# Four of sixteen scan states with their operands exchanged, and the small work of two layer norms moved, in a selective-scan block on 8 cores

## The chip, the cores and the metric

The kernel runs as one program on all 8 cores of a Trainium2 chip. Each core computes 2 of the 16 images, and the cores exchange nothing. The metric is the device time of the slowest core in microseconds (us). Before the change three runs took 1968.10, 1974.92 and 1983.97 us, median 1974.92 us.

Engines are called by the names of the profile: PE is TensorE, PEld its weight loads, DVE is VectorE, ACT is ScalarE, POOL is GpSimd, SP is SyncE (here only a queue that starts transfers), ACTq the transfers that ACT's queue starts.

## The reference, cut to what matters

```
h  = silu(dwconv3x3(conv1x1(x, fc1)))              # 128 -> 256 channels, 64 x 64 tokens
xi, z = split(conv1x1(h, in_proj)); xi = silu(xi)
for k in (forward, backward):                      # two directions over the 4096 tokens
    dt, B, C = x_proj[k] @ xi                      # 16 + 16 + 16 rows
    dt = softplus(dt_proj[k] @ dt + b)             # 256 channels
    for n in range(16):                            # states
        h_n[t] = h_n[t-1] * exp(dt[t] * A[n]) + dt[t] * xi[t] * B[n][t]
        y[t]  += h_n[t] * C[n][t]
y = y0 + y1 + D * xi
y = layernorm(y, eps=1e-6) * silu(z)               # norm 1, over the 256 channels of a token
y = layernorm(conv1x1(y, out_proj), eps=1e-6)      # norm 2
out = conv1x1(y, fc2) + x
```

Everything is float32.

## The kernel before, in words

Channels lie on the 128 partitions in two halves `a`; tokens are cut into windows of 512. One **step** is one window of one direction of one image: 2 images x 2 directions x 8 windows = 32 steps, here numbered 0 to 31. Steps 0 to 7 and 16 to 23 run forward (`k == 0`), steps 8 to 15 and 24 to 31 backward (`k == 1`). Each engine has its own program, an in-order list written by hand: a step is cut into 16 **slots** `n`, one per state, and semaphores join the engines.

For a plain state `n`:

- ACT computes the decay exp(dt * A) into a buffer of a ring of 4 in SBUF (`decays`, L931, two halves). In slot `n` it issues the decay of state `n + 2`.
- DVE multiplies dtx (in PSUM) by the row of B into `u_bank` (PSUM; `make_u`, L1203, two halves), then scans each half (L1210). It does both multiplications before both scans.
- POOL multiplies the scanned h by the row of C (`hc`, L1335, both halves in one instruction). PE transposes hc into PSUM and adds it to y there (`add_y`, L514), three slots later.

For an **exchanged** state (`SWAPPED = (4, 7, 10)`) the two operands change places: POOL computes u into the ring buffer where the decay would lie (L1316), issued in its program right after `hc` of state `n - 3`, and ACT computes the decay into `u_bank` (`swapped_decays`, L951). DVE then only scans. Because `u_bank` is still read by the scans of state `n - 1`, `swapped_decays` first waits for them (`h1` and `h`, one wait per half), and ACT's whole queue waits with it. It stands in ACT's slot `n - 1`, after that slot's `decays` and `keep_carry`.

Besides the states, ACT's list holds per step:

- slot 0: the two SiLUs of a finished projection (`silu_xi_z`, L858) between two table loads (L1059, L1061), in steps 1 to 21 (where `st.finish` is set). PE's first product of slot 1 (`low_ranks`, L546) reuses the bank that holds this xi and waits for the SiLU of xi. PE's additions of the last states of the step before stand behind it.
- slot 1: `keep_carry` copies the last column of states 14 and 15 of the step before (L945), after `decays` of state 3. The scan of state 2 overwrites that ring buffer and waits for the copy. The later copies stand in the odd slots: slot 5 frees the buffer for scan 6, slot 7 for scan 8, slot 13 for scan 14. Then `copy_low`.
- slot 2: the y copy out of PSUM (L1075 in forward, L959 in backward steps) once PE has added all states of the step before.
- slots 3 and 5: `copy_o` (L977), the two halves of the output projection that PE makes in its slots 2 to 5. Slots 3, 4, 5: dt for the next step, ending with two passes over 1024 elements (`dt_softplus`, L920, L922).
- slot 7 and slots 5, 12 or 13: more SiLUs between table loads where a unit of the front part runs. Steps 0 to 5 run two units (`early` and `late`), steps 6 to 20 one (`late`), later steps none.
- even slots: `load_bc`, the transfer that brings two states' rows of B and C (L899).

The norms run one and two windows behind the scan (`post1`: norm 1; `post2`: norm 2), in the backward steps from their second and third window, and in steps 16 and 17. DVE takes norm 1's statistics (L1180, four `bn_stats`) after scan 4 and its moments (L1188) before scan 5, norm 2's both before scan 7; it sets `var_eps` to epsilon with a memset and adds the variance (`norm_var`, L1194). POOL raises to the power -1/2 (L1284), negates the mean (L1287) and multiplies both (L1289). ACT normalizes (`normalize`, L992, four instructions): norm 1 in slot 8, norm 2 in slot 9.

## Time and profile before

The page is of one profiled execution: 1969.61 us, with a span of 1967.8 us on its slowest core (core 4), 5.3 us below the median of the three runs.

| | busy us | share of the span |
|---|---|---|
| DVE | 1764.2 | 90% |
| POOL | 1657.6 | 84% |
| PE | 1470.5 | 75% |
| ACT | 1269.3 | 65% |

The eight cores' spans lie between 1952.4 and 1967.8 us. The mean granted TensorE clock is 0.774 to 0.794 of full speed. Busy shares say who could be the bound. What a change is worth is read from the lists of single instructions with their idle time.

### The profile page before, as it was taken

What the parts mean: (1) busy time and instruction counts of PE and PEld (TensorE: products, weight loads), DVE (VectorE), ACT (ScalarE), POOL (GpSimd) and SP (SyncE); (2) the same over time, 40 slices, a digit from 0 to 9 for tenths busy, and PEclk for the clock granted to TensorE, in tenths of its full rate; (3) what the DMA queues carried; (4) which work ended last, traced back from release to release, by engine and by line L of the source; (5) the groups of instructions that cost most, each with busy time, mean ns of one, the idle gap of its engine ahead of it and who ended that gap; (6) DMA issues with size and microseconds to landing.
All of it is one profiled execution on the core that took longest, in us unless ns stands there. A gap on an engine that the chain in (4) does not pass through costs nothing.

```text
span 1967.8 us, 22693 instructions; the slowest of 8 cores (1952.4 to 1967.8 us)
## 1 busy us (share of the span) xinstructions
PE 1470.5 (75%) x7012; PEld 1113.8 (57%) x7012; DVE 1764.2 (90%) x2192; ACT 1269.3 (65%) x2117; POOL 1657.6 (84%) x868
## 2 busy tenths in 40 slices
PE   6889888897777778878798877765566666766665
PEld 5566666675555556655577655554344444544553
DVE  1089999889999999999999999999999999999991
ACT  1377777776667777677677666665555666656652
POOL 0188898888989998988999888999998989998982
PEclk9877787787888888888777777786766677877776
DMA  3455556555554545455565565544445445544430
GB/s 84 137 168 177 162 188 206 180 177 191 184 189 174 174 170 183 166 189 173 174 199 174 172 208 178 178 170 174 178 168 182 175 152 179 184 164 168 171 129 32
DMA packets 116957, 333.56 MB, mean 170 GB/s; under 512 B 48134, under 2 KB 65872, under 8 KB 84068
## 3 DMA queue, kind: packets, MB, share of 16 engines
q10 hardware_dynamic: 38912, 270.55, 39.0%
q1 hardware_dynamic: 77924, 61.56, 11.6%
q8 instruction: 55, 0.90, 0.2%
q14 instruction: 66, 0.54, 0.1%
HBM read 309.01 MB, written 23.07 MB: 169 GB/s over the span
## 4 chain that ended last, share of the span: by engine, by line
DVE 25%; PE 21%; issue 20%; POOL 18%; ACT 10%; DMA 4%; ACTq 1%; SPq 1%; DVEq 0%; POOLq 0%
DVE h L1210 18%; POOL hc L1335 14%; DVE u_bank L1203 7%; PE y_bank L514 4%; PE post_bank L524 3%; PE pre_bank L556 2%; PE u_bank L524 2%; PE post_bank L609 2%; PE pre_bank L546 2%; DMA dt_b<-in_dt_b 2%; POOL decay L1316 2%; ACT decay L931 1%; ACT u_bank L951 1%; ACT o L992 1%; POOL dt L1304 1%
## 5 line engine op out<-in xcount | busy, mean ns | idle before, releaser
L1335 POOL TENSOR_TENSOR hc<-h,bc_rows 128x1024 f32<-128x1024 f32 x512 | 1203.8, 2361 | 155.4 <-DVE h L1210 147.2
L1210 DVE TENSOR_TENSOR_SCAN h<-decay,carry,u_bank 128x512 f32<-128x512 f32 x728 | 888.6, 1262 | 6.8 <-ACT carry L945 6.6
L514 PE MATMUL y_bank<-ident,hc 128*128 128x128 f32 x4096 | 662.4, 319 | 195.5 <-POOL hc L1335 175.6
L514 PEld LDWEIGHTS y_bank<-ident,hc 128*128 128x128 f32 x4096 | 571.8, 165 | 359.7 <-POOL hc L1335 243.8
L931 ACT ACTIVATE decay<-dt,A 128x512 f32<-128x512 f32 x832 | 550.4, 713 | 70.3 <-DVE h L1210 67.4
L1203 DVE TENSOR_TENSOR u_bank<-dtx_bank,bc_rows 128x512 f32<-128x512 f32 x832 | 529.4, 682 | 58.9 <-ACT dtx_bank L905 57.9
L951 ACT ACTIVATE u_bank<-dt,A 128x512 f32<-128x512 f32 x192 | 130.3, 686 | 225.8 <-DVE h L1210 225.7
L1210 DVE TENSOR_TENSOR_SCAN h<-u_bank,carry,decay 128x512 f32<-128x512 f32 x168 | 205.0, 1261 | 50.0 <-issue 44.0
L1316 POOL TENSOR_TENSOR decay<-dtx,bc_rows 128x1024 f32<-128x1024 f32 x96 | 226.7, 2362 | 22.7 <-DMA bc_rows<-bc_scratch 22.7
L556 PE MATMUL pre_bank<-low_rows,dt_w 16*128 16x512 f32 x128 | 97.5, 851 | 99.0 <-ACT dt_lin L914 98.3
L546 PE MATMUL pre_bank<-xi,low_w 128*48 128x512 f32 x128 | 101.4, 939 | 90.4 <-ACT xi_out L858 50.1
L1304 POOL TENSOR_TENSOR dt<-dt_exp,dt_lin 128x512 f32<-128x512 f32 x64 | 81.6, 1276 | 90.1 <-ACT dt_exp L922 90.1
L524 PE MATMUL pre_bank<-x_halo,conv_w 128*128 128x256 f32 x540 | 145.3, 414 | 0.8 <-DMA x_halo<-in_x 0.8
L524 PE MATMUL post_bank<-x_halo,conv_w 128*128 128x256 f32 x432 | 122.6, 439 | 4.2 <-ACT xi_out L858 4.2
L1210 DVE TENSOR_TENSOR_SCAN h<-decay,u_bank 128x512 f32<-128x512 f32 x104 | 120.7, 1203 | 2.5 <-ACT carry L945 2.0
L524 PEld LDWEIGHTS pre_bank<-x_halo,conv_w 128*128 128x128 f32 x540 | 107.5, 210 | 15.4 <-DMA x_halo<-in_x 1.2
L524 PEld LDWEIGHTS post_bank<-x_halo,conv_w 128*128 128x128 f32 x432 | 92.2, 223 | 21.0 <-issue 7.3
L546 PEld LDWEIGHTS pre_bank<-xi,low_w 128*48 128x48 f32 x128 | 18.5, 170 | 135.5 <-issue 70.3
L556 PEld LDWEIGHTS pre_bank<-low_rows,dt_w 16*128 16x128 f32 x128 | 23.9, 232 | 116.0 <-ACT dt_lin L914 106.4
L1312 POOL TENSOR_TENSOR dtx<-dt,xi 128x512 f32<-128x512 f32 x64 | 81.9, 1281 | 0.0
L609 PE MATMUL post_bank<-out_w,gated 128*128 128x256 f32 x232 | 74.0, 454 | 4.4 <-ACT o L977 4.4
L514 PE MATMUL post_bank<-ident,o 128*128 128x128 f32 x116 | 29.0, 400 | 63.7 <-ACT o L992 63.7
(122 smaller groups left out, 1538.5 us busy)
## 6 DMA issues: line engine op xcount, KB each, us to landing
bc_rows<-bc_scratch ACTq DMA_DIRECT2D x256, 1024.0 KB, 5.2
xi<-xi_scratch SPq DMA_DIRECT2D x32, 512.0 KB, 5.6
xi_scratch<-xi_out SPq DMA_DIRECT2D x32, 256.0 KB, 3.3
z_scratch<-z_out SPq DMA_DIRECT2D x32, 256.0 KB, 4.3
z_in<-z_scratch SPq DMA_DIRECT2D x16, 512.0 KB, 5.1
x_in<-in_x SPq DMA_DIRECT2D x16, 256.0 KB, 5.7
out<-result SPq DMA_DIRECT2D x16, 256.0 KB, 2.7
x_halo<-in_x SPq DMA_DIRECT2D x28, 128.0 KB, 7.8
```

The costliest lines, as they stand in the source:

```text
L514: return mm(out, in_, ident[:, :], is_transpose=True, start=start, stop=True, skip_group_check=True)
L524: last = mm(out, conv_w[:, tap, a * P:(a + 1) * P], x_halo[par][:, dy:dy + ROWS, dx:dx + W], start=(tap == 0), stop=False)
L546: last = mm(pre_bank[0:LOW, :], low_w[:, c, :], xi[par][:, c, :], start=(c == 0), stop=(c == HALVES - 1))
L556: mm(pre_bank[:, :], dt_w[:, a * P:(a + 1) * P], low_rows[0:RANK, :], start=True, stop=True).then_inc(s_dtp, 1)
L609: mm(out, gated[:, c, j * P:(j + 1) * P], out_w[:, c, :], start=(c == 0), stop=False)
L931: last = run(decay[:, n % RING, a, :], dt[s % 2][:, a, :], ACT.Exp, scale=A[:, s // WINS % DIRS, a, n:n + 1])
L951: run(u_bank[a][:, :], dt[s % 2][:, a, :], ACT.Exp, scale=A[:, s // WINS % DIRS, a, n:n + 1]).then_inc(s_sdecay, 1)
L1203: V.tensor_tensor(u_bank[a][:, :], dtx_bank[a][:, :], bc_rows[:, n % C_RING, 0, :], ALU.mult).then_inc(done, 1)
L1210: V.tensor_tensor_scan(h[:, n % RING, a, way], rows[0], rows[1], 0.0 if st.fresh else carry[:, n, a:a + 1], ALU.mult, ALU.add).then_inc(do ...
L1304: G.tensor_tensor(dt[par][:, a, :], dt_exp[:, a, :], dt_lin[:, a, :], ALU.add).then_inc(s_dt, 1)
L1316: G.tensor_tensor(decay[:, n % RING, :, :], dtx[:, :, :], bc_rows[:, n % C_RING, 0, :].rearrange("p (a n) -> p a n", a=1).broadcast_to((P, ...
L1335: G.tensor_tensor(hc[:, n % RING, :, :], h[:, n % RING, :, :], bc_rows[:, n % C_RING, 1, :].rearrange("p (a n) -> p a n", a=1).broadcast_t ...
```

## The change

A step now exchanges four states. Each is given with the POOL slot after which POOL makes its u; a slot above the state is one of the step before. Steps with an early unit (0 to 5) use `EXCHANGED_EARLY`: states 1, 4, 10, 12. All others use `EXCHANGED`: states 1, 4, 7, 10. State 1's `swapped_decays` stands in ACT's slot 0, ahead of the SiLU block. In the even slots `load_bc` now goes ahead of `swapped_decays`. Norm 2's statistics go from before scan 7 to before scan 6, norm 1's from after scan 4 to before scan 8. DVE's memset and addition for epsilon, and POOL's negation, become two small ACT instructions (`moments_out`). Norm 1's power goes from POOL's slot 5 to slot 10, its `normalize` from ACT's slot 8 to slot 12, where it stands ahead of the late SiLU.

```diff
-SWAPPED = (4, 7, 10)
+EXCHANGED_EARLY = ((1, 13), (4, 0), (10, 7), (12, 8))
+EXCHANGED = ((1, 13), (4, 0), (7, 3), (10, 7))
+def exchanged(s):
+    return EXCHANGED if UNITS[s][0] is None else EXCHANGED_EARLY
+def is_swapped(s, n):
+    return any(n == state for state, _ in exchanged(s))
+def made_after(s, n):
+    here = [(s, state) for state, slot in exchanged(s) if slot == n and slot < state]
+    if s + 1 < IMAGES * STEPS:
+        here += [(s + 1, state) for state, slot in exchanged(s + 1) if slot == n and slot > state]
+    return here
...
@@ scalar
+            def moments_out(i, p):
+                act.wait_ge(s_mom[i], BLOCKS * (p + 1))
+                wait(act, s_shift[i], p)
+                run(var_eps[i][:, :], moments[i][:, :, 1], ACT.Identity, bias=eps[:, 0:1]).then_inc(s_ve[i], 1)
+                run(negated[i][:, :], moments[i][:, :, 0], ACT.Copy, scale=-1.0).then_inc(s_neg[i], 1)
...
                     if n + 2 < STATES:
-                        if n + 2 not in SWAPPED:
+                        if not is_swapped(s, n + 2):
                             decays(s, n + 2)
-                    elif not st.last:
+                    elif not st.last and not is_swapped(s + 1, n + 2 - STATES):
                         decays(s + 1, n + 2 - STATES)
                     if n % 2 == 1:
                         keep_carry(st, n)
-                    if n + 1 in SWAPPED:
-                        swapped_decays(s, n + 1)
                     if n % 2 == 0:
                         m = n // 2 + 2
                         if m < STATES // 2:
                             load_bc(s, par, m)
                         elif not st.last:
                             load_bc(s + 1, nxt, m - STATES // 2)
+                    if is_swapped(s, n + 1):
+                        swapped_decays(s, n + 1)
                     if n == 0 and st.finish is not None:
...
                     if st.post2:
+                        if n == 8:
+                            moments_out(1, st.p2)
                         if n == 9:
                             normalize(1, o, st.p2)
...
-                    if st.post1 and n == 8:
+                    if st.post1 and n == 10:
+                        moments_out(0, st.p1)
+                    if st.post1 and n == 12:
                         normalize(0, yt, st.p1)
...
@@ vector
             def norm_moments(i, p):
                 dve.wait_ge(s_stat[i], BLOCKS * (p + 1))
-                wait(dve, s_shift[i], p)
-                V.memset(var_eps[i][:, :], EPS).then_inc(s_ve[i], 1)
+                wait(dve, s_neg[i], p)
                 for j in range(BLOCKS):
                     V.bn_aggr(moments[i][:, j, :], stats[i][:, j, :]).then_inc(s_mom[i], 1)
-            def norm_var(i, p):
-                ...
...
                     if st.post2:
-                        if n == 7:
+                        if n == 6:
                             dve.wait_ge(s_o, 2 * st.p2 + 2)
                             norm_stats(1, o, st.p2)
                             norm_moments(1, st.p2)
                     if st.post1:
-                        if n == 5:
+                        if n == 8:
+                            dve.wait_ge(s_yt, st.p1 + 1)
+                            norm_stats(0, yt, st.p1)
                             norm_moments(0, st.p1)
...
@@ gpsimd
             def inverse_root(i, p):
-                pool.wait_ge(s_ve[i], 2 * p + 2)
+                pool.wait_ge(s_ve[i], p + 1)
+                wait(pool, s_norm[i], p)
                 G.tensor_tensor(rstd[i][:, :], var_eps[i][:, :], minus_half[:, :], ALU.pow).then_inc(s_rstd[i], 1)
-                wait(pool, s_norm[i], p)
+                pool.wait_ge(s_neg[i], p + 1)
                 pool.wait_ge(s_rstd[i], p + 1)
-                G.tensor_tensor(var_eps[i][:, :], moments[i][:, :, 0], minus_one[:, :], ALU.mult).then_inc(s_neg[i], 1)
-                pool.wait_ge(s_neg[i], p + 1)
-                G.tensor_tensor(shift[i][:, :], var_eps[i][:, :], rstd[i][:, :], ALU.mult).then_inc(s_shift[i], 1)
+                G.tensor_tensor(shift[i][:, :], negated[i][:, :], rstd[i][:, :], ALU.mult).then_inc(s_shift[i], 1)
...
-                    if n + 3 in SWAPPED:
-                        make_u(st, n + 3)
-                    if st.post1 and n == 5:
-                        inverse_root(0, st.p1)
+                    for s1, n1 in made_after(st.s, n):
+                        make_u(s1, n1)
                     if st.post2 and n == 7:
                         inverse_root(1, st.p2)
+                    if st.post1 and n == 10:
+                        inverse_root(0, st.p1)
```

## Rows read from the trace of the kernel before

**Rows 1.** The page's costliest groups: line, engine, what, count | busy, mean ns | idle before, releaser.
```profile
L1335 POOL TENSOR_TENSOR hc<-h,bc_rows 128x1024 f32<-128x1024 f32 x512 | 1203.8, 2361 | 155.4 <-DVE h L1210 147.2
L1210 DVE TENSOR_TENSOR_SCAN h<-decay,carry,u_bank 128x512 f32<-128x512 f32 x728 | 888.6, 1262 | 6.8 <-ACT carry L945 6.6
L1203 DVE TENSOR_TENSOR u_bank<-dtx_bank,bc_rows 128x512 f32<-128x512 f32 x832 | 529.4, 682 | 58.9 <-ACT dtx_bank L905 57.9
L1316 POOL TENSOR_TENSOR decay<-dtx,bc_rows 128x1024 f32<-128x1024 f32 x96 | 226.7, 2362 | 22.7 <-DMA bc_rows<-bc_scratch 22.7
```

**Rows 2.** Waits of the whole span: who waited for whom, us in total, times, longest.
```profile
ACT u_bank L951 <- DVE h L1210: 225.7, 133, 4.6
DVE h L1210 <- issue: 53.4, 20, 6.4
DVE h L1210 <- ACT carry L945: 13.2, 9, 2.5
```

**Rows 3.** Timeline of DVE, step 11: start, us, what, [idle before, releaser].
```profile
720.44 2.44 DVE L1210 TENSOR_TENSOR_SCAN h<-decay,carry,u_bank 128x512 f32<-128x512 f32 x2
...
727.51 2.44 DVE L1210 TENSOR_TENSOR_SCAN h<-decay,carry,u_bank 128x512 f32<-128x512 f32 x2
...
733.41 2.43 DVE L1210 TENSOR_TENSOR_SCAN h<-u_bank,carry,decay 128x512 f32<-128x512 f32 x2
735.76 1.38 DVE L1180 BATCH_NORM_STATS2 stats<-yt 128x6 f32<-128x256 f32 x4
...
740.88 0.77 DVE L1194 TENSOR_TENSOR var_eps<-var_eps,moments 128x4 f32<-128x4 f32 x1
...
745.25 1.41 DVE L1180 BATCH_NORM_STATS2 stats<-o 128x6 f32<-128x256 f32 x4
...
749.15 2.46 DVE L1210 TENSOR_TENSOR_SCAN h<-u_bank,carry,decay 128x512 f32<-128x512 f32 x2 [2.08 <-issue]
751.53 0.14 DVE L1194 TENSOR_TENSOR var_eps<-var_eps,moments 128x4 f32<-128x4 f32 x1
...
752.78 2.44 DVE L1210 TENSOR_TENSOR_SCAN h<-decay,carry,u_bank 128x512 f32<-128x512 f32 x2
...
774.40 2.45 DVE L1210 TENSOR_TENSOR_SCAN h<-decay,carry,u_bank 128x512 f32<-128x512 f32 x2 [1.49 <-ACT carry L945]
```

**Rows 4.** Timeline of ACT, the same step 11.
```profile
719.40 1.28 ACT L1059 ACT_TABLE_LOAD   x1
...
723.58 1.34 ACT L931 ACTIVATE decay<-dt,A 128x512 f32<-128x512 f32 x2
724.82 0.18 ACT L945 COPY carry<-h 128x4 f32<-128x4 f32 x1
...
732.36 0.69 ACT L951 ACTIVATE u_bank<-dt,A 128x512 f32<-128x512 f32 x1 [3.15 <-DVE h L1210]
733.53 0.69 ACT L951 ACTIVATE u_bank<-dt,A 128x512 f32<-128x512 f32 x1 [0.48 <-DVE h L1210]
...
744.63 0.59 ACT L977 COPY o<-post_bank 128x512 f32<-128x512 f32 x1 [4.00 <-PE post_bank L610]
...
750.93 2.08 ACT L992 ACTIVATE yt<-yt,shift,rstd 128x256 f32<-128x256 f32 x4
```

**Rows 5.** Timeline of ACT, step 2, an early step.
```profile
212.13 1.28 ACT L1059 ACT_TABLE_LOAD   x1
...
222.85 1.01 ACT L1075 COPY y<-y_bank 128x1024 f32<-128x1024 f32 x1 [4.30 <-PE y_bank L514]
...
225.53 0.69 ACT L951 ACTIVATE u_bank<-dt,A 128x512 f32<-128x512 f32 x1 [0.35 <-DVE h L1210]
```

**Rows 6.** Timeline of DVE: first scans of steps 2, 6 and 9.
```profile
213.61 2.45 DVE L1210 TENSOR_TENSOR_SCAN h<-decay,carry,u_bank 128x512 f32<-128x512 f32 x2
...
444.85 1.27 DVE L1210 TENSOR_TENSOR_SCAN h<-decay,carry,u_bank 128x512 f32<-128x512 f32 x1
...
605.28 2.44 DVE L1210 TENSOR_TENSOR_SCAN h<-decay,carry,u_bank 128x512 f32<-128x512 f32 x2
```

More of the change, by code:

```diff
@@ L159, in carries_for @@
     return carries_before(s) + (n // 2 + 1 if s % WINS < WINS - 1 else 0)
+def exchanged(s):
[7 more added lines that the diff above has]
+    return here
 def swapped_before(count):
     s, n = divmod(count, STATES)
-    return s * len(SWAPPED) + sum(m < n for m in SWAPPED)
+    return sum(len(exchanged(t)) for t in range(s)) + (sum(state < n for state, _ in exchanged(s)) if n else 0)
 def plain_before(count):
@@ L261, in build @@
         var_eps = [sb(f"var_eps{i}", [P, BLOCKS]) for i in range(2)]
+        negated = [sb(f"negated{i}", [P, BLOCKS]) for i in range(2)]
         rstd = [sb(f"rstd{i}", [P, BLOCKS]) for i in range(2)]
@@ L1033, in _ @@
                 fill_dtx(0, a)
-            decays(0, 0)
-            decays(0, 1)
+            for n in (0, 1):
+                if not is_swapped(0, n):
+                    decays(0, n)
             def step(st):
@@ L1125, in _ @@
             copy_o(end - 2, 1, pre_bank)
+            moments_out(0, end - 1)
             normalize(0, yt, end - 1)
@@ L1133, in _ @@
                     finish_out(end - 2)
+                moments_out(1, p)
                 normalize(1, o, p)
@@ L1184, in norm_moments @@
                 dve.wait_ge(s_stat[i], BLOCKS * (p + 1))
-                wait(dve, s_shift[i], p)
-                V.memset(var_eps[i][:, :], EPS).then_inc(s_ve[i], 1)
+                wait(dve, s_neg[i], p)
                 for j in range(BLOCKS):
                     V.bn_aggr(moments[i][:, j, :], stats[i][:, j, :]).then_inc(s_mom[i], 1)
-            def norm_var(i, p):
-                dve.wait_ge(s_ve[i], 2 * p + 1)
-                dve.wait_ge(s_mom[i], BLOCKS * (p + 1))
-                V.tensor_tensor(var_eps[i][:, :], var_eps[i][:, :], moments[i][:, :, 1], ALU.add).then_inc(s_ve[i], 1)
             def step(st):
@@ L1219, in step @@
                         dve.wait_ge(s_bc[n // 2 % C_PAIRS], 16 * (2 * s + n // C_RING + 1))
-                    if n not in SWAPPED:
+                    if not is_swapped(s, n):
                         wait(dve, s_h1, count)
@@ L1268, in _ @@
             norm_moments(0, end - 1)
-            norm_var(0, end - 1)
             for p in (end - 2, end - 1):
@@ L1273, in _ @@
                 norm_moments(1, p)
-                norm_var(1, p)
         @block.gpsimd
@@ L1324, in _ @@
                 dt_times_x(0, 0, a)
+            for n, slot in exchanged(0):
+                if slot > n:
+                    make_u(0, n)
             def step(st):
```

24 lines of the change are left out of this document (8 added, 16 removed).

## The prediction

> **What bounds the kernel now.** I read the page first: DVE is busy 90% and POOL 84% of the span, so these two are near their limit. Its groups give prices: a plain state costs DVE two products and two scans, an exchanged state two scans, and POOL 2.36 us for one u [rows 1]. Next the waits. ACT stands 225.7 us for DVE ahead of exchanged decays, DVE stands 53.4 us with no releaser named and 13.2 us for the carry copies of ACT [rows 2]. Then DVE's timeline of one step. From scan 0 to scan 2 it takes 7.07 us, so 3.54 us for a plain state, and the exchanged state 4 takes 2.35 us [rows 3]. A step without waits is 13 x 3.54 + 3 x 2.36 = 53.1 us, which steps 20 to 22 reach. The others are longer. From scan 0 of step 2 to that of step 6 there are 231.2 us, 57.8 a step; steps 6 to 8 take 53.5 each [rows 6]; steps 10 to 13 take 60.5 to 61.3 and steps 26 to 30 58.2 to 59.8. So DVE's work is the bound, plus waits that come from ACT's list: ACT is 65% busy, but in order. In what follows T is the start of a step's scan 0.
>
> **The floor.** One more exchange saves 3.54 - 2.36 = 1.18 us a step, 38 us over 32 steps, wherever ACT and POOL keep up. POOL's side: 20 large products x 2.36 and four halves for dt x 1.28 are 52.3 us, with gates, powers and shifts in the norm steps about 57. That fits the steps below, and DVE waits for POOL only if a u comes late. The u of state 10 is made after hc of state 7, ends about 5 us behind scan 7 and is wanted 7 us behind it.
>
> **The hold in slot 0.** State 1's exchanged decays wait for the scans of state 0, and now stand ahead of the SiLU block. For state 4 the second half starts 0.12 us after the scans of state 3 end (733.53 against 733.41) and takes 0.69 us [rows 3, 4]. So in slot 0 it starts at T + 2.5, and the first table load starts at T + 3.2; before, it started at T - 1.04 in step 11 [rows 4]. From that load to the carry copy of slot 1 ACT needs 724.82 - 719.40 = 5.42 us, all of it its own work. The copy therefore ends at T + 8.8. Scan 2 waits for it and starts at T + 8.85; before it started at T + 7.07, without the hold it would be T + 5.9. Two states on, scan 4 starts at 8.85 + 3.54 + 2.36 = T + 14.75, against T + 12.97 before [rows 3]. The exchange that should give 1.18 us costs **1.8 us** in each step with a SiLU block and a carry. Steps 6, 7, 19, 20, 21: +8.9, less 1.5 for rows of B that state 10 waited for and that `load_bc` now asks for earlier (22.7 us of POOL's idle time are this wait, mostly hidden [rows 1]). Step 8 needs no carry; there the y copy decides: +0.6. In steps 14, 15 and 18 the xi window lands so late that slot 1 starts behind T + 8 anyway: 0. Sum for the steps without norms: **+8.0**. Steps 22 to 24 have no SiLU block and get the 1.18, plus their waits at state 10: **-5.0**.
>
> **Early steps.** Here the y copy comes late: at T + 9.24, 10.7 us behind the table load, because PE's `low_ranks` waits for the SiLU of xi and two additions and a piece of convolution follow [rows 5, 6]. The block moves by 4.7 us and all of this with it: y copy at T + 13.9, the decays of state 5 and the carry 2.25 us, exchanged decay of state 4 at T + 16.2 (before T + 11.9 [rows 5]), scan 4 at T + 16.9 instead of 12.97. What goes is the stall of 3.4 to 6.4 us ahead of the exchanged state 7, which is plain now (most of DVE's 53.4 us [rows 2]). What is late next: slot 5's carry, which scan 6 waits for, stands behind the decays of 7 (T + 25.2, scan 6 would be ready at 24.0), slot 7's carry puts scan 8 at T + 33.5 (before 30.8), and after the SiLUs of slot 7 the exchanged decay of 10 puts scan 10 at T + 39.8 (before 36.7). State 12 gives back 1.18. Steps 1 to 5: +2.0 each, **+10**. Step 0 has no block: it loses most of its stall, **-4**.
>
> **Norm steps.** In step 11 norm 2's half o lands at 745.2, which is 11.8 us after scan 4 starts: ACT's dt, PE's dt and out projections, then the copy for which ACT idled 4.00 us [rows 3, 4]. This chain starts at the exchanged decay of state 4 and doesn't get shorter. Scan 7 starts 4.0 us behind it (softplus, decays of 8, exchanged decay of 7). So from scan 4 to scan 7 is given by ACT and PE, 15.7 us. Before, norm 1's statistics and moments (1.3 + 0.3 us), the small add and norm 2's statistics lay inside this wait and cost nothing. After, norm 2's statistics at state 6 wait 4.7 us for o, and then 1.67 + 2.36 us bring scan 7 to the same place. Norm 1's statistics, ahead of scan 8 now, have no such cover: **+1.6**, less DVE's removed add, 0.14 us.
>
> `normalize` of norm 1 takes 2.0 us [rows 4]. In slot 8 it was hidden. In slot 12 it stands ahead of the late SiLU with its two table loads, the decays of 15 and slot 13's carry, and scan 14 already waits 1.49 us for that carry [rows 3]. So **+2.0** in steps 10 to 14 and 16, none in 26 to 31, which have no late unit, and 1.0 in step 15, where there was slack. If that cover were whole, it would be 0.
>
> Sums: step 9: 1.8 + 1.6 - 0.3 = 3.1. Steps 10 to 13: 1.8 + 1.5 + 2.0 = 5.3, 21.2 together. Steps 14, 15: 2.7 (the 0.9 that the ends of ACT's chain give back taken off) and 2.6. Step 16: 5.3, step 17: 1.3. **+36.2**. Steps 25 to 31 have no SiLU block: -1.18 + 1.6 - 0.3 = +0.1 for 25, +0.4 each for 26 to 30, and -2.0 for the last, which has no dt to make: **+0.1**.
>
> The new ACT instructions, two a norm, have no row. The nearest is the carry copy of 4 columns, 0.18 us [rows 4], the far end a half copy, 0.59 us. I take 0.2 each: at slots 8 and 10 ACT then waits for DVE or PE anyway; at the far end, and uncovered, 4 x 0.4 us in 14 norm steps would add 22. POOL loses 0.25 us a norm; it waits for DVE there, so 0.
>
> The small add of DVE takes 0.77 us where POOL is inside a product and 0.14 us where it is not [rows 3]. The Trainium skill (SBUF — State Buffer, the section on SBUF's two separate sides) says that a DVE instruction with two SBUF inputs and a POOL instruction that reads SBUF shut each other out for a whole instruction; by that the removed adds would give up to 0.6 us each, some 7 us, and the trace agrees with the mechanism. In the sum it is 0, as this add stands inside the wait for o.
>
> **Sum.** -4 + 10 + 8.0 - 5.0 + 36.2 + 0.1 = +45.3 us. On the profiled execution, 1969.6, that is 2015, 2.0% above the median of the runs, 1974.9. The end of the kernel (norms after the last scan) changes by less than 1.
>
> **Rivals.** (1) *The exchange pays*, chance 0.15: slower is wrong if scan 2 doesn't wait for the carry and the statistics still lie in waits. Then 38 us go, and of the stalls ahead of state 7 some 24: 1908 at best, with half of it 1939. For it speaks that DVE is 90% busy and ACT 65%; against it that ACT's 5.42 us behind the table load are contiguous work [rows 4]. It decides at T + 5.9: a carry copy before that pays. (2) *Only the hold costs*, 0.13: o comes earlier since DVE and PE queue differently, or the late SiLU finds slack, and +33 us of the norm steps fall away: 1982, no change that can be told. (3) *POOL is late*, 0.08: its list grows by 2.36 us a step; with gate and power behind it, u of 10 or hc delays DVE by 1 to 2 us in the 14 norm steps, on top of the forecast: 2029 to 2043. Before, POOL waited 147.2 us for DVE [rows 1], which speaks against. (4) The forecast, 0.64, 2000 to 2030. Also possible inside it is that PE, idle 4.7 us longer ahead of `low_ranks`, runs at a lower granted clock.
>
> **Numbers.** Likeliest 2015. The range goes from 1978, which takes in rival 2, to 2035: the small ACT instructions at their far end, or POOL's first 1 us. Left out are rival 1 and most of rival 3. A change under 1%, 20 us, can't be told from none. Faster 0.15, same 0.13, slower 0.72.
>
> **What would show it.** Right: in steps with a SiLU block the first table load 3.2 us behind scan 0, DVE idle about 2.9 us ahead of scan 2 for ACT's carry, scan 4 at T + 14.75 and in steps 1 to 5 near T + 17; DVE waiting 4 to 5 us for o ahead of norm 2's statistics; `bn_stats` of yt ahead of scan 8 with nothing hidden; scan 14 waiting 3 to 4 us in steps 10 to 13; steps 22 to 24 near 52 us. Wrong: steps 6 to 13 shorter than before, or DVE waits whose releaser is POOL's u.

## The result, and the profile after

The changed kernel takes 1998.68 us, the median of 4 runs (1998.05 to 2001.24). The kernel before, run beside it, takes 1971.51 us. The ratio is **1.0133**, with a 95% interval of 1.0079 to 1.0187: slower by 0.8 to 1.9%. The profiled execution took 1998.05 us, with a span of 1996.2 us on core 5; the span before was 1967.8 us, so 28.4 us are to be found.

First where they are. A step's length is the time from its scan 0 to the next step's, taken from DVE's timeline as the median of the eight cores, in us for all steps of a class. Step 31 is taken up to its last scan.

| Steps | Before | After | Difference | Forecast |
| --- | --- | --- | --- | --- |
| 0 | 57.7 | 52.9 | -4.8 | -4 |
| 1 to 5 | 287.4 | 290.1 | +2.7 | +10 |
| 6, 7, 8, 18 to 21 | 374.0 | 383.8 | +9.8 | +8.0 |
| 22 to 24 | 159.2 | 155.3 | -3.9 | -5.0 |
| 9 | 54.7 | 57.9 | +3.2 | +3.1 |
| 10 to 14, 16 | 358.0 | 377.4 | +19.4 | +29.2 |
| 15, 17 | 119.3 | 121.8 | +2.5 | +3.9 |
| 25 to 30 | 347.5 | 351.7 | +4.2 | +2.1 |
| 31 | 54.8 | 52.9 | -1.9 | -2.0 |

The signs are those of the forecast. The two large misses are the early steps and the norm steps. The differences add up to 31.2 us, as medians of eight cores, where 28.4 lie between the two slowest cores. Steps 1 to 5 vary most from execution to execution: two later runs of the kernel before, with edits that don't touch them (`b_before_ahead`, `e_filled`), took 281.1 and 283.9 us there. The classes 0, 6 to 8 with 18 to 21, and 22 to 24, which `e_filled` leaves alone as well, agree within 0.3 us.

The page's groups of the kernel after, as in [rows 1]:

```profile
L1358 POOL TENSOR_TENSOR hc<-h,bc_rows 128x1024 f32<-128x1024 f32 x512 | 1202.3, 2359 | 111.7 <-DVE h L1239 108.0
L1239 DVE TENSOR_TENSOR_SCAN h<-decay,carry,u_bank 128x512 f32<-128x512 f32 x672 | 819.8, 1261 | 72.8 <-ACT carry L967 72.7
L1232 DVE TENSOR_TENSOR u_bank<-dtx_bank,bc_rows 128x512 f32<-128x512 f32 x768 | 487.6, 680 | 58.3 <-ACT dtx_bank L927 57.8
L1336 POOL TENSOR_TENSOR decay<-dtx,bc_rows 128x1024 f32<-128x1024 f32 x128 | 302.0, 2359 | 29.7 <-DMA bc_rows<-bc_scratch 28.1
```

The exchange did what it says: 64 fewer products on DVE (832 to 768), 32 more on POOL (96 to 128), at the same price of one. DVE is busy 1720.1 us, 86% where it was 90%. It got less work, and idles more. The waits say for what:

```profile
ACT u_bank L973 <- DVE h L1239: 311.4, 191, 6.3
DVE h L1239 <- ACT carry L967: 100.2, 40, 5.6
DVE stats L1216 <- ACT o L999: 52.2, 12, 17.9
DVE h L1239 <- issue: 6.8, 13, 1.5
```

Against [rows 2], ACT waits 86 us more for DVE ahead of exchanged decays, and DVE's wait for the carry went from 13.2 to 100.2 us. The stall ahead of the exchanged state 7, which stood as "issue", went from 53.4 to 6.8. Of the 52.2 us for o, 17.9 stand at the end, in step 31.

DVE's timeline of step 11 after, on core 5, beside [rows 3]; T is 728.11:

```profile
728.11 2.44 DVE L1239 TENSOR_TENSOR_SCAN h<-decay,carry,u_bank 128x512 f32<-128x512 f32 x2
...
737.02 2.45 DVE L1239 TENSOR_TENSOR_SCAN h<-decay,carry,u_bank 128x512 f32<-128x512 f32 x2 [2.94 <-ACT carry L967]
...
742.93 2.43 DVE L1239 TENSOR_TENSOR_SCAN h<-u_bank,carry,decay 128x512 f32<-128x512 f32 x2
...
751.14 1.41 DVE L1216 BATCH_NORM_STATS2 stats<-o 128x6 f32<-128x256 f32 x4 [1.05 <-ACT o L999]
...
755.22 2.43 DVE L1239 TENSOR_TENSOR_SCAN h<-u_bank,carry,decay 128x512 f32<-128x512 f32 x2
...
758.75 1.39 DVE L1216 BATCH_NORM_STATS2 stats<-yt 128x6 f32<-128x256 f32 x4
...
760.47 2.42 DVE L1239 TENSOR_TENSOR_SCAN h<-decay,carry,u_bank 128x512 f32<-128x512 f32 x2
...
782.89 2.45 DVE L1239 TENSOR_TENSOR_SCAN h<-decay,carry,u_bank 128x512 f32<-128x512 f32 x2 [2.31 <-ACT carry L967]
```

Scan 2 waits 2.94 us for the carry and starts at T + 8.91, scan 4 at T + 14.82. The statistics of o wait 1.05 us, where 4.7 were forecast. From scan 7 to scan 8 it is 5.25 us, of which 1.7 are norm 1's statistics, uncovered. Scan 14 waits 2.31 us.

ACT's timeline of the same step, beside [rows 4]:

```profile
730.58 0.69 ACT L973 ACTIVATE u_bank<-dt,A 128x512 f32<-128x512 f32 x1 [0.48 <-DVE h L1239]
731.29 1.28 ACT L1089 ACT_TABLE_LOAD   x1
...
736.71 0.18 ACT L967 COPY carry<-h 128x4 f32<-128x4 f32 x1
...
750.51 0.59 ACT L999 COPY o<-post_bank 128x512 f32<-128x512 f32 x1 [1.32 <-PE post_bank L632]
...
757.27 0.29 ACT L1013 ACTIVATE var_eps<-moments,eps 128x4 f32<-128x4 f32 x1
757.47 0.19 ACT L1014 ACTIVATE negated<-moments 128x4 f32<-128x4 f32 x1
...
775.47 2.07 ACT L1021 ACTIVATE yt<-yt,shift,rstd 128x256 f32<-128x256 f32 x4
777.56 1.28 ACT L1145 ACT_TABLE_LOAD   x1
```

State 1's decays end, the table load starts at T + 3.18, and the carry copy that scan 2 needs is the last of 5.6 us of ACT's own work. Half o ends at 751.10, 8.2 us behind scan 4; before it was 11.8. And `normalize` of norm 1 stands right ahead of the late SiLU's table load. The two small ACT instructions cost 0.29 and 0.19 us.

### The profile page after: what moved, and what is told of

Its sections match the earlier page's. It is cut to its first block, busy times and chain, and to the rows that moved or that the text cites. A ratio compares the mean times of both kernels' runs of the same rounds, so it can differ in the third digit from the quotient of the medians.

```text
span 1996.2 us, 22781 instructions; the slowest of 8 cores (1977.8 to 1996.2 us)
## 1 busy us (share of the span) xinstructions
PE 1422.8 (71%) x7012; PEld 1068.2 (54%) x7012; DVE 1720.1 (86%) x2064; ACT 1281.5 (64%) x2181; POOL 1722.6 (86%) x868
## 4 chain that ended last, share of the span: by engine, by line
POOL 30%; issue 22%; PE 15%; DVE 13%; ACT 13%; DMA 4%; ACTq 1%; SPq 1%; DVEq 0%; POOLq 0%
POOL hc L1358 21%; DVE h L1239 10%; POOL decay L1336 5%; PE y_bank L536 4%; DVE u_bank L1232 3%; PE pre_bank L568 3%; ACT decay L953 3%; DMA dt_b<-in_dt_b 2%; POOL dtx L1331 2%; PE u_bank L546 2%; PE post_bank L546 2%; ACT u_bank L973 2%; POOL dt L1323 1%; ACT L1089 1%; POOL rstd L1305 1%
## 5 line engine op out<-in xcount | busy, mean ns | idle before, releaser
L1358 POOL TENSOR_TENSOR hc<-h,bc_rows 128x1024 f32<-128x1024 f32 x512 | 1202.3, 2359 | 111.7 <-DVE h L1239 108.0
L1239 DVE TENSOR_TENSOR_SCAN h<-decay,carry,u_bank 128x512 f32<-128x512 f32 x672 | 819.8, 1261 | 72.8 <-ACT carry L967 72.7
L536 PE MATMUL y_bank<-ident,hc 128*128 128x128 f32 x4096 | 639.0, 310 | 232.1 <-POOL hc L1358 211.7
L536 PEld LDWEIGHTS y_bank<-ident,hc 128*128 128x128 f32 x4096 | 547.3, 161 | 396.5 <-POOL hc L1358 283.2
L1232 DVE TENSOR_TENSOR u_bank<-dtx_bank,bc_rows 128x512 f32<-128x512 f32 x768 | 487.6, 680 | 58.3 <-ACT dtx_bank L927 57.8
L953 ACT ACTIVATE decay<-dt,A 128x512 f32<-128x512 f32 x768 | 507.5, 712 | 23.2 <-DVE h L1239 18.8
L973 ACT ACTIVATE u_bank<-dt,A 128x512 f32<-128x512 f32 x256 | 175.2, 689 | 311.8 <-DVE h L1239 311.4
L1336 POOL TENSOR_TENSOR decay<-dtx,bc_rows 128x1024 f32<-128x1024 f32 x128 | 302.0, 2359 | 29.7 <-DMA bc_rows<-bc_scratch 28.1
L1239 DVE TENSOR_TENSOR_SCAN h<-u_bank,carry,decay 128x512 f32<-128x512 f32 x224 | 272.9, 1259 | 20.2 <-ACT carry L967 14.7
L546 PE MATMUL post_bank<-x_halo,conv_w 128*128 128x256 f32 x432 | 111.2, 406 | 10.6 <-ACT xi_out L880 10.6
L927 ACT COPY dtx_bank<-dtx 128x512 f32<-128x512 f32 x64 | 37.1, 589 | 91.4 <-DVE u_bank L1232 64.5
L559 PE MATMUL pre_bank<-hidden,in_w 128*128 128x256 f32 x216 | 67.5, 468 | 12.7 <-ACT hidden L888 12.7
```

What stands on the lines that cost most here:

```text
L536: return mm(out, in_, ident[:, :], is_transpose=True, start=start, stop=True, skip_group_check=True)
L546: last = mm(out, conv_w[:, tap, a * P:(a + 1) * P], x_halo[par][:, dy:dy + ROWS, dx:dx + W], start=(tap == 0), stop=False)
L953: last = run(decay[:, n % RING, a, :], dt[s % 2][:, a, :], ACT.Exp, scale=A[:, s // WINS % DIRS, a, n:n + 1])
L973: run(u_bank[a][:, :], dt[s % 2][:, a, :], ACT.Exp, scale=A[:, s // WINS % DIRS, a, n:n + 1]).then_inc(s_sdecay, 1)
L1232: V.tensor_tensor(u_bank[a][:, :], dtx_bank[a][:, :], bc_rows[:, n % C_RING, 0, :], ALU.mult).then_inc(done, 1)
L1239: V.tensor_tensor_scan(h[:, n % RING, a, way], rows[0], rows[1], 0.0 if st.fresh else carry[:, n, a:a + 1], ALU.mult, ALU.add).then_inc(do ...
```

## The experiments

All ratios are to the kernel before, run beside each.

**Only three exchanged states** (`a_three`): the rest of the change alone.

```diff
-EXCHANGED_EARLY = ((1, 13), (4, 0), (10, 7), (12, 8))
-EXCHANGED = ((1, 13), (4, 0), (7, 3), (10, 7))
+EXCHANGED_EARLY = ((4, 0), (10, 7), (12, 8))
+EXCHANGED = ((4, 0), (7, 3), (10, 7))
```

> The changed kernel with state 1 no longer exchanged: states 4, 7, 10 (early steps 4, 10, 12), all else as changed. Theory (the hold in slot 0 costs what the exchange saves): scan 4 goes back from T + 14.83 to T + 12.97 in steps 6, 7, 9 to 15 and 19 to 21, and from T + 17.1 to T + 12.97 in steps 1 to 5. Steps 6, 7, 19 to 21 win 1.9 us each (about 10), steps 1 to 5 about 3 each (15), steps 22 to 31 lose 1.18 each (12), step 0 loses 1.2. In the norm steps 10 to 15 PE stands idle again ahead of its second dt projection and o lands 11 to 12 us after scan 4 instead of 8, which takes back the 1.9 us and up to 1.8 more each (0 to 11). Sum 1985 to 1996 us. Rival (the exchange pays by itself and only the norms cost): every step loses 1.18 us, 2030 us or more. Rival (o does not depend on it): 1985.

1980.62 us, ratio 1.0106 (1.0039 to 1.0173), 4 us under the range that was expected. Steps 1 to 5 take 267.0 us, 20.4 under the kernel before: with states 10 and 12 exchanged in place of 7 and 10, and rows of B asked for earlier, nothing stalls. State 1 costs all of that again: 23.1 us between this run and the kernel after, where 15 were expected. Steps 6 to 8 and 18 to 21 fall from 383.8 to 371.4 us, a hold of 1.8 each. Where no SiLU block stands, state 1's exchange pays: without it steps 22 to 24 take 3.6 us more and steps 25 to 30 take 10.8 more (362.5 in place of 351.7). The steps 10 to 14 and 16 stay at 377.9: without the hold scan 4 starts at T + 12.97 again, but scan 4 to scan 8 takes 19.5 us in steps 10 to 13 where it takes 18.3 in the kernel after. So the hold is partly hidden there by what it moves.

**Only the exchange** (`a_norms_back`): the kernel before with the change's `exchanged`, `is_swapped`, `made_after` and where they are used; the norms stay as before.

```diff
-SWAPPED = (4, 7, 10)
+EXCHANGED_EARLY = ((1, 13), (4, 0), (10, 7), (12, 8))
+EXCHANGED = ((1, 13), (4, 0), (7, 3), (10, 7))
```

> The exchange part of the change alone (four states, rows ahead of the decays in PSUM); the norms as before: statistics at states 4, 5 and 7, epsilon by DVE, power in slots 5 and 7, normalize of norm 1 in slot 8. Theory (norm 1's statistics and its normalize lost their cover): in steps 10 to 14 and 16 scan 14 waits 2 us less for the carry and scan 8 comes about 0.5 us earlier, in steps 9 and 25 to 31 the statistics are hidden again, 1.6 us each. 26 us less than the changed kernel: 1973 us, so the exchange alone is worth nothing. Rival (the norms' moves are neutral and the exchange costs it all): 1996 to 2000 us. Rival (the exchange pays once the norms are out of its way): 1960 us or less.

1988.46 us, ratio 1.0118 (1.0089 to 1.0146), where 1973 was expected: a miss. The steps 10 to 14 and 16 did come down by 15.1 us against the kernel after, to 362.3, so the moved norm work costs that much there. But the steps 26 to 30 went to 302.3 us and step 31 to 58.4, above either kernel. DVE's and POOL's timelines of step 28 in this run show what holds them:

```profile
1714.07 0.06 DVE L1208 MEMSET var_eps<- 128x4 f32 x1
...
1716.61 5.63 DVE L1216 TENSOR_TENSOR var_eps<-var_eps,moments 128x4 f32<-128x4 f32 x1
1722.16 1.28 DVE L1225 TENSOR_TENSOR u_bank<-dtx_bank,bc_rows 128x512 f32<-128x512 f32 x2
...
1715.21 2.35 POOL L1339 TENSOR_TENSOR decay<-dtx,bc_rows 128x1024 f32<-128x1024 f32 x1
1717.53 4.69 POOL L1361 TENSOR_TENSOR hc<-h,bc_rows 128x1024 f32<-128x1024 f32 x2
1722.32 1.02 POOL L1306 TENSOR_TENSOR rstd<-var_eps,minus_half 128x4 f32<-128x4 f32 x1
```

The addition of epsilon, 0.14 and 0.77 us in [rows 3], takes 5.63 us; in steps 27 to 31 it takes 5.55 to 5.66 us on every core. It begins inside one of POOL's products and ends when two more have gone by and POOL itself must wait, for this very addition.

**That addition on ScalarE** (`b_norms_act`): all exchanges as after, norm work at the old places, epsilon and negation by `moments_out`.

```diff
                     if st.post2:
-                        if n == 6:
+                        if n == 7:
...
                     if st.post1:
-                        if n == 8:
-                            dve.wait_ge(s_yt, st.p1 + 1)
-                            norm_stats(0, yt, st.p1)
+                        if n == 5:
                             norm_moments(0, st.p1)
...
+                    if st.post1 and n == 4:
+                        dve.wait_ge(s_yt, st.p1 + 1)
+                        norm_stats(0, yt, st.p1)
...
-                    if st.post1 and n == 10:
+                    if st.post1 and n == 5:
                         moments_out(0, st.p1)
-                    if st.post1 and n == 12:
+                    if st.post1 and n == 8:
                         normalize(0, yt, st.p1)
```

> All exchanges as in the kernel after; statistics, moments, root and normalize stand where the kernel before has them; but the small norm work stays on ScalarE (epsilon inside the bias of its read, negated mean as its own small product), so that DVE does not add two SBUF operands. It differs from the run a_norms_back (1988.46 us) by that alone. Theory 1 (in a_norms_back DVE's 128x4 add of two SBUF tiles was held 5.63 us until POOL's row of products ended, in the steps 25 to 31): the hold goes, -5 us in each of 6 or 7 steps, some 30 us, so 1955 to 1962 (ratio 0.995 to 1.0). Theory 2 (what held the add was the statistics' own wait for o, and any successor waits as long): the time stays at 1985 to 1990 (ratio 1.01 to 1.013).

1967.24 us, ratio 1.002 (0.9996 to 1.0045), just above the expected 0.995 to 1.0. Steps 26 to 30 take 289.3 us in place of 302.3, steps 25 and 31 together 8.7 less, the others almost the same. So the addition was the hold, worth some 20 us of 1988, and the part of the change that moves it to ScalarE pays. (The run also takes the memset off DVE and the negation off POOL, 0.06 and 0.2 us each.) In the kernel before, none of the 32 additions of any core took over 1.29 us.

Against the kernel after, this run differs in nothing but the places of the two norms' work. It takes 22.6 us less in steps 9 to 17 and 9.1 less in steps 25 to 31, which is all that the changed kernel loses. So with the norms at their old places the exchange, its holds and the small ACT instructions come out even with the kernel before, and the moved places are the loss.

**One input in place of two** (`d_one_input`): `a_norms_back` with the addition as a sum with a number.

```diff
-                V.tensor_tensor(var_eps[i][:, :], var_eps[i][:, :], moments[i][:, :, 1], ALU.add).then_inc(s_ve[i], 1)
+                V.tensor_scalar(var_eps[i][:, :], moments[i][:, :, 1], EPS, None, op0=ALU.add).then_inc(s_ve[i], 1)
```

> The run a_norms_back (exchange as after, norms as before) with one instruction changed: DVE's addition of epsilon takes the variances plus an immediate number, so one SBUF input where the addition had two. Engine, place, waits and the memset are the same. Theory 1 (what held this addition 5.63 us in the steps 25 to 31 is that it reads two SBUF tiles while POOL's products follow each other without a gap): it takes 0.1 to 0.3 us everywhere, state 6 in steps 25 to 31 goes back to some 3.5 us, and the time falls from 1988 to 1965 to 1970 us, where the norms' small work on ScalarE is too (ratio to before 1.000 to 1.004). Theory 2 (any small instruction of DVE at this place is held, whatever it reads): 1986 to 1991 (ratio 1.011 to 1.013).

1992.29 us, ratio 1.0109 (1.0076 to 1.0141): the first theory fell. DVE's timeline of this run:

```profile
1718.71 5.60 DVE L1216 TENSOR_SCALAR var_eps<-moments 128x4 f32<-128x4 f32 x1
```

With one SBUF input it is held as long. But "any small instruction" is not true either: in `a_norms_back` the memset at 1714.07 passes in 0.06 us while POOL is inside a product, and so do the aggregates around it. The Trainium skill (SBUF — State Buffer, the section on SBUF's two separate sides) describes the ports that DVE and POOL share as an exclusive lock, taken for a whole instruction by a DVE instruction with two SBUF inputs or in a mode that uses two ports. The trace agrees that they shut each other out, with 5.63 us; whether the sum with a number ran in such a mode no run here shows. But by that section the addition would only wait for the product that runs when it comes, and here it was held past that one's end, over the next two as well.

**State 1 behind the SiLU block** (`a_behind`).

```diff
-                    if is_swapped(s, n + 1):
+                    if n > 0 and is_swapped(s, n + 1):
                         swapped_decays(s, n + 1)
...
                         nc.scalar.preload_act_table_set(LN_EXP_SET)
+                    if n == 0 and is_swapped(s, 1):
+                        swapped_decays(s, 1)
```

> The changed kernel with the exchanged decays of state 1 issued behind the SiLU block of slot 0, not ahead of it. Theory (hold): the first table load goes back to about T - 1, scan 1 waits 1.5 us instead, the carry of slot 1 ends at T + 5.9, scan 4 starts at T + 13.3 instead of T + 14.83, in steps 1 to 5 at T + 13.3 instead of T + 17.1. Steps 1 to 5 win 2.5 us each, steps 6 to 9 and 18 to 21 1.5 each; the norm steps 10 to 15 lie between 1.5 us less and 2 us more, as o lands between 8 and 12 us after scan 4. 1978 us, between 1968 and 1989. Rival (ACT's work in slots 0 to 2 is too long however it is ordered): scan 4 stays at T + 14.8, 1998 us.

1976.51 us, ratio 1.0074 (1.0045 to 1.0103): a hit in time. In steps 1 to 5, though, scan 4 came down to T + 15.2 only, where T + 13.3 was expected. Steps 6 to 8 and 18 to 21 are back at 373.6 us, steps 1 to 5 at 279.2. The norm steps keep their loss (379.1).

**Normalize of norm 1 one slot earlier** (`a_slot11`).

```diff
+                    if st.post1 and n == 11:
+                        normalize(0, yt, st.p1)
...
-                    if st.post1 and n == 12:
-                        normalize(0, yt, st.p1)
```

> The changed kernel with norm 1's normalize moved from ACT's slot 12 to slot 11, ahead of the copy of norm 2's second half, where ACT waits for PE. Theory (in slot 12 it pushes the late SiLU and with it the carry that scan 14 waits for): scan 14 waits 1.2 to 2 us less in steps 10 to 14 and 16, 8 to 12 us in all: 1987 to 1991 us. Rival (the wait of scan 14 comes from the SiLU and PE alone): no change, 1998.

2007.57 us, ratio 1.0242 (1.0175 to 1.0308), where 1987 to 1991 us were expected: a miss. The steps 10 to 14 and 16 gain 6.6 us, but 26 to 30 lose 10.6: there ACT comes to it before POOL's shift is ready, and scan 14, which did not wait, waits 0.8 to 3.5 us. In step 11 too ACT, with work to do, stands for it:

```profile
778.12 0.60 ACT L1021 ACTIVATE yt<-yt,shift,rstd 128x256 f32<-128x256 f32 x1 [1.16 <-POOL shift L1308]
```

**The output chain ahead of state 4's decays.** Why did o land 3.6 us earlier behind scan 4 than forecast? PE's timelines of step 11, the kernel before first:

```profile
729.03 1.12 PE L556 MATMUL pre_bank<-low_rows,dt_w 16*128 16x512 f32 x2
...
735.95 2.07 PE L556 MATMUL pre_bank<-low_rows,dt_w 16*128 16x512 f32 x2 [4.78 <-ACT dt_lin L914]
...
738.96 1.91 PE L609 MATMUL post_bank<-out_w,gated 128*128 128x256 f32 x4
```

and the kernel after:

```profile
742.35 1.12 PE L578 MATMUL pre_bank<-low_rows,dt_w 16*128 16x512 f32 x2
...
745.47 1.12 PE L578 MATMUL pre_bank<-low_rows,dt_w 16*128 16x512 f32 x2 [0.97 <-ACT dt_lin L936]
...
747.05 1.03 PE L631 MATMUL post_bank<-out_w,gated 128*128 128x256 f32 x4
```

In both, on the cores shown, the second projection starts 2.54 us behind scan 4, so what starts this chain is as forecast. From there to the copy of o it takes 8.68 us before and 5.04 us after: PE is busy throughout both stretches, so the whole difference lies in its work. With the hold PE's first dt projection comes late, PE idles 0.97 us ahead of the second in place of 4.78, and the same matmuls run at the upper of the granted clock's two levels (2.4 GHz) where they ran at the lower (1.2 GHz). The rows of the windows (us; busy PE, PEld, DVE, ACT, POOL; granted clock; DMA share, GB/s) show it for just these stretches, before and then after:

```profile
735.95:744.63 8.68, 8.68 (x26) 6.08 (x27) 8.68 (x18) 3.74 (x8) 8.68 (x5) 0.57 0.86 276
```

```profile
745.47:750.51 5.04, 5.04 (x26) 3.79 (x27) 4.62 (x6) 3.73 (x7) 5.04 (x3) 1.00 1.11 363
```

Over the whole of steps 10 to 14 the granted clock is 0.86 before and 0.89 after. The faster chain is no feature of the changed kernel alone. In the kernel before it stands in the same step 11 on cores 0, 2 and 3, beside the slow one of core 4: there the first projection starts 0.4 us ahead of scan 4, the second takes 1.12 us, and half o lands 7.8 us behind scan 4.

Two runs take the hold of state 4's decays off this chain, one on each kernel (`b_before_ahead`, `b_after_ahead`), with the same edit in ACT's slot 3 (the two calls go from their old places, and the kernel before has `n + 1 in SWAPPED` in the last test):

```diff
+                    front = n == 3 and st.early is None
+                    if front and st.post2:
+                        copy_o(st.p2, 0)
+                    if front and not st.last:
+                        dt_linear(s + 1, 0)
                     if is_swapped(s, n + 1):
                         swapped_decays(s, n + 1)
```

> The kernel before, with one thing moved: in the steps without an early unit, ScalarE's copies of o and its linear part of dt (the 4 PSUM reads that end in dt's second projection) stand ahead of the exchanged decays of state 4 in its third slot instead of behind them. Nothing else is changed. Theory 1: the output chain of a norm step is late because ScalarE is held by the decays of state 4 for 2.7 to 4.3 us at that place, and TensorE then stands idle 4.78 us ahead of its second dt projection. With the order turned, o lands 6 to 7 us earlier, scan 7 is no longer late in steps 10 to 13 and 26 to 30, and the kernel comes to about 1944 us beside 1964 for the kernel before (ratio 0.985 to 0.995). Theory 2: the chain is set by POOL's shifted products or TensorE's own work, and the time stays at 1964 (ratio 0.998 to 1.003). Theory 3: the decays of state 4, now behind, make scan 4 late by the 4 reads, 1.5 to 3 us in some 20 steps: 1990 or more.

> The kernel after, with the same one thing moved: the copies of o and the linear part of dt ahead of the exchanged decays in ScalarE's third slot, in the steps without an early unit. Theory 1 (the output chain hangs on that hold): the statistics of the second norm no longer wait for o, -1.2 to -3 us in each of steps 10 to 15, up to -4.9 us in each of steps 26 to 30, some 36 us in all, so about 1955 to 1965 us beside 1964 for the kernel before (ratio 0.995 to 1.0). Theory 2 (o is bound elsewhere): it stays at 1990 to 2000 (ratio 1.013 to 1.018).

On the kernel before it gives 1951.92 us, ratio 0.995 (0.9923 to 0.9976), a gain, at the small end of what the first theory gives. PE's weight loads wait 17.8 us for dt's linear part, as this run's waits say, where they waited 106.4 us:

```profile
PEld pre_bank L556 <- ACT dt_lin L914: 17.8, 23, 5.8
```

Steps 26 to 30 take 286.0 us in place of 292.8. (This profiled execution took 1963.83 us, 12 above the median, and 6.3 us of what it has less than the profiled kernel before lie in steps 1 to 5, which the edit doesn't touch. So its rows show where the edit acts, and not the size of the gain.) The steps 10 to 14 and 16, though, go from 358.0 to 364.2, and on the kernel after the result is 2021.91, ratio 1.0287 (1.0238 to 1.0335), a plain miss. Its ACT and DVE timelines of step 11 show the reason:

```profile
750.42 0.58 ACT L999 COPY o<-post_bank 128x512 f32<-128x512 f32 x1
752.07 0.69 ACT L935 ACTIVATE dt_exp<-pre_bank,dt_b 128x512 f32<-128x512 f32 x1 [1.06 <-PE pre_bank L578]
...
753.23 1.30 ACT L973 ACTIVATE u_bank<-dt,A 128x512 f32<-128x512 f32 x2
...
754.11 2.46 DVE L1244 TENSOR_TENSOR_SCAN h<-u_bank,carry,decay 128x512 f32<-128x512 f32 x2 [2.76 <-issue]
```

Where PE is late, ACT waits for its projection with state 4's decays behind it, and scan 4 pays 2.76 us. The order that suits the chain only pays where PE is early. That was the third theory of the first expectation, which I had priced for the kernel before and left out for the kernel after.

**Filling PE's idle time** (`e_filled`): does the clock fall because PE idles ahead of that projection?

```diff
-                    dt_proj(s1, n - 3)
+                    dt_proj(s1, n - 3, 4 if n == 3 and st.post1 else 1)
```

> The kernel before with one addition: in the norm steps without an early unit TensorE does its first dt projection four times into the same bank (each time from zero, so the result is the same) before it signals it. The three extra ones, 1.12 us each, fill 3.4 us of the 4.8 to 5.2 us in which TensorE idles ahead of its second dt projection, and end before ScalarE is done with the exchanged decays of state 4, so nobody waits for them. It is more work for TensorE and removes no wait. Theory 1 (the output chain behind this idle time is long because TensorE comes out of it at the lower of its two granted clocks: second dt projection 2.07 us in place of 1.12, out projection 1.91 in place of 1.03): the second dt projection takes 1.1 us, half o lands some 8 us behind scan 4 in place of 11.8, scan 7 of steps 10 to 13 and 26 to 30 comes 2 to 3.5 us sooner, 20 to 25 us in all: 1940 to 1948 us beside 1968 for the kernel before (ratio 0.986 to 0.992). Theory 2 (the projections are slow for another reason, such as what else reads at that time, or the low clock comes anyway): 1966 to 1972 (ratio 0.999 to 1.002).

1982.56 us, ratio 1.0082 (1.0051 to 1.0112). Neither theory has the time, and the first one's mechanism fell; the low clock comes anyway. PE in step 12 of core 4:

```profile
794.56 3.95 PE L557 MATMUL pre_bank<-low_rows,dt_w 16*128 16x512 f32 x8
798.44 1.97 PE L514 MATMUL y_bank<-ident,hc 128*128 128x128 f32 x8
800.65 2.07 PE L557 MATMUL pre_bank<-low_rows,dt_w 16*128 16x512 f32 x2 [0.24 <-ACT dt_lin L916]
```

PE idles 0.24 us and the second projection still takes 2.07. In step 11 of the same core the window from 738 to 746 reads so:

```profile
738.00:746.00 8.00, 8.00 (x22) 5.04 (x22) 5.94 (x13) 5.05 (x9) 7.15 (x6) 0.50 0.72 256
```

PE is busy all 8 us at a granted clock of 0.50. In the 10 us ahead of them it was busy throughout too, at 0.84:

```profile
728.00:738.00 10.00, 10.00 (x43) 6.15 (x42) 8.72 (x13) 4.62 (x8) 9.72 (x6) 0.84 0.65 164
```

What lowers it there stays open; it is not the idle time just before. The fill was of matmuls with 16 rows, and another kind wasn't tried. The time was lost where low ranks come late: scan 4 to scan 8 takes 20.4 us in place of 18.6 in steps 10 to 13. In step 11 half o lands 12.0 us behind scan 4 on the cores whose first projection starts 4.4 us ahead of it, and 13.7 to 14.8 where it starts 2.2 us ahead or less. There the extra matmuls were in the way, against what was expected of them.

**The pieces that pay** (`c_best`, `d_free`, `d_mix`): the norms as in `b_norms_act`, state 1 exchanged only in steps 22 to 31, which have no unit to finish, else three exchanges. `c_best` has the reordering in slot 3 too, `d_free` has not, `d_mix` has it in the norm steps alone.

```diff
-EXCHANGED_EARLY = ((1, 13), (4, 0), (10, 7), (12, 8))
+EXCHANGED_EARLY = ((4, 0), (10, 7), (12, 8))
+EXCHANGED_BUSY = ((4, 0), (7, 3), (10, 7))
 def exchanged(s):
-    return EXCHANGED if UNITS[s][0] is None else EXCHANGED_EARLY
+    if UNITS[s][0] is not None:
+        return EXCHANGED_EARLY
+    return EXCHANGED if UNITS[s - 1][1] is None else EXCHANGED_BUSY
...
+                    front = n == 3 and st.early is None and st.post1
```

> What the runs so far point to, put together: the norms' small work on ScalarE at the old places, the exchange of four states only in steps without a finished unit (22 to 31), three exchanged states elsewhere (4, 7, 10; 10 and 12 beside an early unit), and the copies of o and linear part of dt ahead of the decays of state 4. By the pieces: steps 1 to 5 -20 us (as in the run a_three), steps 22 to 24 -4, steps 6 to 8 and 18 to 21 0, step 0 and 31 -6, output chain -10 in steps 10 to 13 and -8 to -16 in 26 to 30. From 1964 that is 1908 to 1925 (ratio 0.971 to 0.980). Rival: the gain of steps 1 to 5 is there but the output chain is bound elsewhere: 1935 to 1942 (ratio 0.985 to 0.989). Rival: the pieces do not add, because ScalarE's decays behind the moved reads make scan 4 late: 1960 or more.

> The run c_best without its reordering in ScalarE's third slot: state 1 exchanged only in steps 22 to 31, three exchanged states elsewhere, the norms' small work on ScalarE at the old places, the decays of state 4 ahead of the copies of o as in the kernel before. If the reordering is worth what the pieces of c_best and b_norms_act say: steps 22 to 24 back to 155.3 (-3.7), 26 to 31 at 342 (+4), 10 to 14 and 16 at 350 to 358 (0 to +8): 1930 to 1941 us beside 1932 for c_best (ratio to before 0.983 to 0.988). Rival: without the reordering TensorE idles ahead of its second dt projection again and scan 7 waits 3 us more in ten steps: 1960 (ratio 0.998).

> The run c_best with its reordering in ScalarE's third slot only in the steps with a norm (9 to 16, 25 to 31). Expected: steps 22 to 24 from 159.0 to 155.3, steps 6, 8 and 18 to 21 unchanged, the rest as in c_best: 1926 to 1930 us (ratio to before 0.981 to 0.984). Rival: what the steps 22 to 24 gain the next ones give back, because the chain of the output is the same length: 1932 (ratio 0.984 to 0.986).

`c_best` took 1932.26 us, ratio 0.9844 (0.9801 to 0.9886), `d_free` 1936.82 and 0.9838 (0.9792 to 0.9884), `d_mix` **1928.16 us, ratio 0.9787** (0.9751 to 0.9823). `c_best` misses its expected 1908 to 1925; the other two times lie in their ranges. The intervals of the three overlap, so what the reordering adds is not shown by the times. Against the kernel before, `d_mix` has -17.1 us in steps 1 to 5, -10.1 in 9 to 17, -3.9 in 22 to 24, -10.1 in 25 to 31, -3.1 in step 0 and -2.8 in the rest: 47 us as medians of the cores, 44.6 between the slowest cores, and some 6 of it can be the spread of steps 1 to 5. It beats both kernels, by parts of the change, placed step class by step class, and by the reordering in slot 3, which is no part of the change; `d_free` shows that most of the gain comes without it.

## Why the prediction came out as it did

The forecast was slower, by 45.3 us on the profiled execution. It was slower, by 28.4, inside the range. Step by step:

- **The hold in slot 0**, 1.8 us: right. Scan 0 to scan 4 went from 12.97 to 14.87 us in steps 6, 7, 19, 20, 21, and `a_three` (12.97) and `a_behind` (13.4) take it away. Steps 6 to 8 and 18 to 21 come out at +9.8 for a forecast of +8.0: step 18, taken at 0 since its xi window lands late in the rows, does so on core 4 alone (55.7 us, the median is 53.1) and pays its 1.8 us too. The table load at T + 3.2, the wait of 2.9 us for the carry and scan 4 at T + 14.75 all stand in the rows.
- **Early steps**, +2.0 each: mis-sized, 0.5 each. Up to scan 4 it is right (T + 17.1 for a forecast of 16.9). The term that failed is what is late next. From scan 4 to scan 8 I reckoned 16.6 us, it took 14.6. The size of the miss is less sure than this: against the 281.1 and 283.9 us of the two other runs, +2.7 would be +9.0 and +6.2. In step 2 scan 6 does not wait, and scan 8 waits a little:

```profile
225.75 2.46 DVE L1239 TENSOR_TENSOR_SCAN h<-u_bank,carry,decay 128x512 f32<-128x512 f32 x2 [2.19 <-ACT carry L967]
...
240.38 2.45 DVE L1239 TENSOR_TENSOR_SCAN h<-decay,carry,u_bank 128x512 f32<-128x512 f32 x2 [0.37 <-ACT carry L967]
```

- **Norm steps 10 to 13**, +5.3 each: mis-sized, 3.0 each. Of its three terms the hold is right (+1.87). The second, from scan 4 to scan 8, was to be +1.5 and is -0.3: the step "this chain starts at the exchanged decay of state 4 and doesn't get shorter" failed, as the wait for o was 1.05 us in place of 4.7. The chain does start where I had it, 2.54 us behind scan 4, and it gets shorter behind that: half o lands 8.2 us behind scan 4 in steps 11 and 12 and 9.8 in step 10, as medians of the cores, where it was 10.5, 11.2 and 11.4. The 11.8 us that I built on are core 4's. PE's share of it ran at the upper clock; the runs leave open why. I had named a lower clock as possible; it was higher (1.00 for 0.57 in the windows above). Norm 1's statistics cost their 1.6 us, and were paid out of this: with them at their old place, in `b_norms_act`, scan 4 to scan 8 takes 17.1 us, where it is 18.3 in the kernel after and 18.6 in the kernel before. The third term, `normalize`, was 2.0 and is 1.5 from scan 9 to scan 14.
- **Steps 14 and 16**, +2.7 and +5.3: +2.9 and +4.9, but by luck. In step 14 the normalize and its wait cost 2.9 us from scan 9 to scan 14 and the statistics nothing; in step 16 scan 4 came 4.1 us later, where 1.8 was forecast, and scan 4 to scan 8 got shorter by 0.9.
- **Steps 26 to 30**, +0.4 each: +0.8. The chain has no hold there and stays long: half o lands 10.8 to 12.0 us behind scan 4 in steps 27 to 29 of core 5, and the statistics wait 3.7 to 4.9 us, as forecast. The place of the statistics, 1.3 us a step by the forecast, is what `b_norms_act` takes away: 9.1 us in steps 25 to 31.
- **Steps 22 to 24, 9, 0 and 31**: right within 1.1 us a class. The small ACT instructions, taken at 0.2 us, are 0.29 and 0.19, without anyone waiting.
- **The small addition**, taken at 0: right for this change, which removes it, but the run with the exchange alone shows what it would have cost beside four exchanges, some 20 us. Its bound from the rows of before, 0.77 us, was no bound; on other cores of that trace it took up to 1.29.

Rival 1, the exchange pays, is true for the steps without a SiLU block alone; of the 33 us that rival 2 takes off the norm steps, 11 came true (25.1 us in steps 9 to 17 for a forecast of 36.2). Rival 3 is excluded: POOL waits 108.0 us for DVE, and DVE 1.2 us for POOL.

## What to carry to other kernels

Taking work off the busiest engine pays only if the engine that gets it in return isn't made to stand, in order, ahead of something that the busiest engine wants next: price the queue behind the waiting instruction. Place such an exchange where that queue is empty, step class by step class, and not in all steps. A stretch that one forecasts as "unchanged" while everything ahead of it is shifted should be compared with steps of the same trace in which the shift already happens: step 14 of the kernel before, whose low ranks come late on core 4, has o 7.8 us behind scan 4 there, and would have shown the miss. So would the other cores: step 11 itself, which the forecast was built on, has 11.8 us on core 4 and 7.8 on cores 0, 2 and 3. What one core shows in one step is one draw of several.
